# Third sweep of a blocked Chebyshev kernel: early pair products moved together, layernorm and repeat product moved

**Profile.** The page is one execution under the profiler, slowest core; times in us unless marked ns, Lnnn a source line. Parts: engine busy times, 40 slices in busy tenths (PEclk is TensorE's granted clock), DMA queues, the critical chain, the costliest instruction groups (busy, mean ns, idle before and its releaser), DMA issues.

```text
span 1761.9 us, 18964 instructions
## 1 busy us (share of the span) xinstructions
PE 1674.7 (95%) x7600; PEld 1065.4 (60%) x7600; DVE 1025.6 (58%) x1114; ACT 812.1 (46%) x877; POOL 47.4 (3%) x85
## 2 busy tenths in 40 slices
PE   5889999999999999899999999999999999999986
PEld 1234555566677777678888884456555665666432
DVE  0012233445667787688889884466555665667255
ACT  0012223345556666577777772344444454455110
POOL 4200000000000000000000000000000000000000
PEclk9999999999999999999999999999999999999998
DMA  9999999999999999699999997999999999999996
GB/s 380 413 411 403 413 414 414 412 412 408 398 390 375 371 374 346 243 342 359 365 374 365 375 383 282 421 349 382 406 414 414 414 409 412 402 420 404 421 421 249
DMA packets 96680, 676.70 MB, mean 384 GB/s; under 512 B 11344, under 2 KB 13392, under 8 KB 14928
## 3 DMA queue, kind: packets, MB, share of 16 engines
q1 hardware_dynamic: 93152, 671.13, 94.7%
q10 hardware_dynamic: 3440, 4.36, 0.8%
HBM read 673.35 MB, written 2.10 MB: 383 GB/s over the span
## 4 chain that ended last, share of the span: by engine, by line
PE 82%; DMA 12%; DVE 3%; ACT 1%; issue 1%; DVEq 0%; SPq 0%; ACTq 0%
PE acc L588 19%; PE acc L590 18%; PE acc L592 18%; DMA a_ring<-a_blocks 12%; PE acc L600 10%; PE spare L613 6%; PE turned L671 2%; PE side L600 2%; PE side L613 2%; DVE a_low L771 2%; PE turned L703 1%; PE turned L613 1%; PE acc L613 1%; PE turned L664 1%; ACT a_high L435 1%
## 5 line engine op out<-in xcount | busy, mean ns | idle before, releaser
L771 DVE TENSOR_TENSOR a_low<-a_ring,a_high 128x1024 fp32r<-128x1024 f32 x708 | 849.0, 1226 | 364.9 <-ACT a_high L435 347.1
L435 ACT ACTIVATE a_high<-a_ring 128x1024 fp32r<-128x1024 f32 x708 | 731.1, 1056 | 483.1 <-DMA a_ring<-a_blocks 309.5
L588 PE MATMUL acc<-a_high,operand 128*128 128x512 f32 x1416 | 569.2, 402 | 26.7 <-DVE a_low L771 19.6
L590 PE MATMUL acc<-a_low,operand 128*128 128x512 f32 x1416 | 556.2, 393 | 0.0
L592 PE MATMUL acc<-a_high,operand 128*128 128x512 f32 x1416 | 555.9, 393 | 0.0
L588 PEld LDWEIGHTS acc<-a_high,operand 128*128 128x128 f32 x1416 | 268.4, 190 | 131.1 <-DVE a_low L771 46.8
L600 PE MATMUL acc<-a_ring,raw 128*64 128x512 f32 x640 | 299.4, 602 | 25.7 <-DMA a_ring<-a_blocks 25.6
L600 PE MATMUL side<-a_ring,raw 128*64 128x512 f32 x696 | 311.8, 602 | 0.0
L592 PEld LDWEIGHTS acc<-a_high,operand 128*128 128x128 f32 x1416 | 268.3, 189 | 58.2
L590 PEld LDWEIGHTS acc<-a_low,operand 128*128 128x128 f32 x1416 | 268.8, 190 | 52.4
L600 PEld LDWEIGHTS acc<-a_ring,raw 128*64 128x64 f32 x640 | 80.3, 137 | 191.4 <-issue 139.2
(11 more groups left out here) (80 smaller groups left out, 611.4 us busy)
## 6 DMA issues: line engine op xcount, KB each, us to landing
a_ring<-a_blocks SPq DMA_DIRECT2D x638, 1024.0 KB, 9.7
x_turned<-x_cols SPq DMA_DIRECT2D x16, 128.0 KB, 13.8
raw<-x_rows ACTq DMA_DIRECT2D x4, 512.0 KB, 8.0
out<-total ACTq DMA_DIRECT2D x8, 256.0 KB, 9.5
w_all<-weights ACTq DMA_DIRECT2D x2, 64.0 KB, 19.8
bias_all<-bias ACTq DMA_DIRECT2D x1, 32.0 KB, 23.8
```

What stands on the lines that cost most here:

```text
L435: act.activation(a_high[:, n % HALVES, :], a_ring[:, b.slot, part], ACT.Copy).then_inc(s_high, 1)
L588: nc.tensor.matmul(acc[:, row.place, :], rounded, a_high[:, n % HALVES, part], start=first and t == 0, stop=False, skip_group_check=True)
L590: nc.tensor.matmul(acc[:, row.place, :], rounded, a_low[:, n % HALVES, part], start=False, stop=False, skip_group_check=True)
L771: nc.vector.tensor_tensor(a_low[:, n % HALVES, :], a_ring[:, b.slot, part], a_high[:, n % HALVES, :], ALU.subtract).then_inc(s_low, 1)
```

**Timings so far.**

- median of three runs: 1763.89 us (1763.79 to 1764.04)
- profiled execution: 1763.79 us, span 1761.9 us
- granted TensorE clock, mean: 0.988
- PE busy: 1674.7 us (95%)
- DVE busy: 1025.6 us (58%)
- ACT busy: 812.1 us (46%)
- HBM read: 673.35 MB, 383 GB/s over the span
- chain of waits that ended last: PE 82%, DMA 12%, DVE 3%, ACT 1%

**Computes.**

```python
def reference(x, adj, weights, bias, t):
    # L0: Chebyshev, K = 3; adj is 8192 x 8192 float32, x is 8192 x 64
    T_prev = x
    out = T_prev @ weights[0]
    T_curr = adj @ x
    out = out + T_curr @ weights[1]
    for k in range(2, 4):
        T_next = 2.0 * (adj @ T_curr) - T_prev
        out = out + T_next @ weights[k]
        T_prev, T_curr = T_curr, T_next
    x = layernorm(x + out + bias)
    # L1
    outer = 0.01 * sum(x * (adj @ x), axis=1, keepdims=True)
    return layernorm(x + 1.0 - 0.1 * x - outer)
```

**Patch.** The order of the items of a row of the third sweep is written anew, and with it the places of `post`, `again` and `late`. With l for a lower (split) block, P for a pair and D for the diagonal block, and the place of each step ahead of or behind an item:

| row | before | after |
|---|---|---|
| 4 | l0 P l1 P l2 l3 D | l0 P P l1 l2 l3 D |
| 6 | l0 l1 P l2 l3 l4 l5 P D | the same |
| 7 | l0 l1 P l2 l3 ... l6 P D | the same |
| 8 to 14 | l0 l1 P l2 l3 P l4 ... P l(r-1) P D | l0 l1 P P l2 l3 l4 ... P l(r-1) P D |
| 15 | l0 l1 P l2 l3 P l4 ... l11 P l12 P l13 P l14 P D | l0 l1 P P l2 ... l13 P P l14 P P D |

From row 7 on, `post` goes from behind l1 to behind l2, `again` from ahead of l3 to ahead of l2, and TensorE's part of `late` from behind l5 to behind l4.

```diff
-        behind = {1 + 2 * k if r > OPEN else k: b for k, b in enumerate(early)}
-        behind.update({r - len(late) + k: b for k, b in enumerate(late)})
-        items = []
-        for k in range(r):
-            items += [lower[k], behind[k]] if k in behind else [lower[k]]
+        n_first = 2 if r > OPEN else 1
+        items = lower[:n_first] + early + lower[n_first:r - 1] + late[0::2] + lower[r - 1:] + late[1::2]
         items.append(Block(r, r, "diagonal"))
         row = Row(DOWN3, r, items, rows[-1] if rows else None, turn_at=1, post_at=items.index(lower[2]))
         if r < OPEN + 3:
             row.again_at, row.late_at = items.index(lower[3]) + 1, len(items) - 1
         else:
-            row.post_at = 1
-            row.again_at, row.late_at = items.index(lower[3]), items.index(lower[5]) + 1
+            row.again_at, row.late_at = items.index(lower[2]), items.index(lower[4]) + 1
```

**Forecast.** The prediction took TensorE and the loads to bind the third sweep together until 1630 us, then loads alone. Eight rows' stalls of 24 us, less 6 us, gave +18; less about 1 for row 15: 1781 us, between 1767 and 1797.

**Effect.** Run time went up by 2.8%.

The kernel after takes 1813.05 us (1812.86 to 1813.23) where the kernel before took 1763.97 us beside it: ratio 1.028, 95% interval 1.0263 to 1.0295, slower by 49.1 us. The forecast was 1781 us, between 1767 and 1797.

What follows compares the result with a forecast made beforehand.

Steps and rivals of the forecast that it cites:

- The stretch is bound by TensorE and the loads together: Third sweep, 1233 to 1630 us: PE busy in all 397 us, DMA share 1.00; lost PE time costs what loads lose.
- The chain in a row: Rows from 8 on: block 2 lands later, `post` ends near 1436.2, PE ready at 1431: about 5 us stall.
- Loads that run 2 us ahead once TensorE is late: Eight rows of the third sweep: block 2 gains perhaps 2 us, about 3 us a row stay, 24 us in all.
- Six us off for gaps that the loads had anyway, and one for the last row: 6 us off for closing and load gaps (share 0.90, 1145 to 1189 us); about 1 us off for row 15.
- The strongest way to the other side: Loads stay saturated, slack behind 1630 us swallows stalls, row 4 frees slots sooner: about 1761 us; chance of faster 0.04.

**Why the prediction had the right cause and too small a price.**

The forecast was 17 us slower; the kernel was 49 us slower. The main cause of the 49 us: in rows 8 to 15 of the third sweep two steps that depend on each other were moved past each other. VectorE's layernorm (`post`) was put behind the split of lower block 2, and that block lands 8 to 12 us after the row's start once both pairs are loaded ahead of it. TensorE's repeat product (`again`), which needs the layernorm's result, was put ahead of block 2, so it waits (36.6 us in the eight rows) and runs at half clock when the wait is over (18 us). With `post` alone put back behind block 1 the kernel took 1757.2 us (ratio to the kernel before 0.997), so the place of `post`, with all else as in the changed kernel, costs about 55 us. With `again` (and `late`, which follows it) alone put back behind block 2 it took 1775.7 us (1.0069): the loss is 13 us and not 49. With only `post` moved, the pairs apart and `again` in its old place, the kernel took 1767.5 us (1.0028). How much the pairs together add was not tried with `again` ahead of block 2. With `again` behind it they added 8 us (13.1 us slower than the kernel before, against 4.9). By an estimate from the trace with only `post` moved, `again` ahead of block 2 would wait some 27 us in all even with the pairs apart.

- **The stretch is bound by TensorE and the loads together, and a stall mid-sweep costs what it makes the loads lose.** Held for the stall: the load share fell from 1.00 to 0.92 from 1233 to 1630 us, the step of `late` in the last row came 47.9 us late and the end 49 us late. But a share of 1.00 was not the loads' limit: with `post` put back the loads moved 417 GB/s in that stretch and not 411, and rows were shorter by what TensorE saved.
- **The chain in a row: block 2 lands, is split, the layernorm runs, `again` waits.** Held. Without any gain for the loads the forecast had, for row 12, block 2 landing 11.1 us behind the row's start, the layernorm done at 18.9, TensorE through with the pairs at 13.7 and a wait of about 5 us. Measured in that row: 10.6, 18.4, 13.7, and a wait of 4.74 us.
- **Loads that run 2 us ahead once TensorE is late, so 3 us a row and 24 us in all.** This step failed. It moved the landing from 11.1 to 9.1 us. In row 12 the gain was 0.5 us, and in six of the eight rows block 2 landed 10.6 to 12.0 us behind the start; why it landed at 8.1 and 9.2 in the other two (rows 8 and 10) the runs do not show. The eight rows waited 2.29, 5.16, 3.39, 4.87, 4.74, 6.16, 5.06 and 4.89 us: 36.6 us, a mean of 4.6. In the rows where the chain of waits shows it, it leads from the landing back to the end of the last pair of the row before, which freed the slots: full slots let the loads gain little.
- **The clock.** The sum had no term for it. After such a wait the granted clock stood at 0.50, the 1.2 GHz level, in all of `again` in five rows and in nearly all of it in the other three (mean 0.53 to 0.54): `again` took 3.4 to 3.6 us in the eight rows and not the 1.82 us that it took behind the pairs with `post` put back, together 14 us, and in five of them the split products behind it lost another 0.7 to 1.0 us, 4 us in all. Its matmuls show it, 1.06 us each and not 0.59. With the waits of seven rows filled by 56 small products of zeros each, the clock stood at 1.00 in those rows and the kernel took 1798.6 us, some 14 us less (10 to 19, as its times spread). The Trainium skill, "TensorE: Matmul & The Clock Gate", section "HAM oscillation — how this bites in real kernels", describes this pattern: a wait long enough to lower the clock, and the next piece starting cold every time; the trace agrees, with 0.50 in `again` behind these waits.
- **Six us off for gaps that the loads had anyway, and one for the last row.** Nothing in the runs bears this out: the gaps of the early rows (share 0.92 from 1145 to 1233 us before, 0.91 after) stayed, and the last row waited 4.89 us like the others.
- **What was missed to the other side.** The new order holds a gain: with `post` in its old place it took 5.4 us less than the kernel before, and the trace puts most of that down to products of one kind standing together. The forecast priced pairs and split products alike wherever they stand.

The account, from the traces: 36.6 us of waits + 0.7 us of the same wait in row 7 + 18 us of half clock = 55 us, less the 5.4 us that the new order gives = 50 us; measured 49.1.

The strongest way to the other side, that the loads stay saturated and the slack behind the sweep swallows the stalls, did not happen. The load share fell to 0.92, the last row was 47.9 us late and the end 49 us: a stage bound by loads gave nothing back, as the loads were late too.

**What to carry to other kernels.**

When one engine's step feeds another's, moving the first later and the second earlier spends the same slack twice: compare when the result is there with when it is wanted. A step that others wait for should not stand behind work that waits for a load which the same change moves later. Price such a move by when that load lands in the row: the rows of the kernel before gave 11.1 us where 10.6 was measured, and it was the discount on top, for which no row stood, that failed. When a wait of some microseconds comes on TensorE in every row, price what runs behind it at the lower clock too, and if the wait can't be taken away, move independent products into it (moving `again` behind one split product brought back some 36 of 49 us). A change of order can hold a gain and a loss together; try its parts alone: the new order with `post` in its old place was worth 0.3%, and the place of `post` hid it.

**What the hardware showed beyond this.**

Changes between kinds of matmul cost something even with TensorE never idle and its clock at 1.00: a split product (12 matmuls, 128 x 128 weights) between pairs took 2.94 us, inside a run 2.72 to 2.78; a pair followed by a split product 3.59 us, by another pair 3.49. With four changes fewer a row (the new order with `post` in its old place), rows came out 0.5 to 0.75 us shorter, and the loads, bound to TensorE by the ring, ran at 417 GB/s and not 411. What makes the change cost was not tried.

Matmuls of bf16 zeros that no result needs, put into the waits, kept the clock up: 56 of 128 columns in 3.30 us, 59 ns each. The Trainium skill, "TensorE: Matmul & The Clock Gate", section "Wait — 56ns, not 53.3ns?", has such matmuls follow each other at 55.6 ns at the full clock; the trace's 59 ns is near it.
